# Cross-attention and a mixture of 64 experts: narrow products in the last two chunks, with one chunk's weight columns read from a table

### What is the reference?

```python
def _mlp(x, gw, uw, dw):
    return jax.nn.silu(x @ gw.T) * (x @ uw.T) @ dw.T
B, S, _ = hidden_states.shape          # 32, 128
x = hidden_states.reshape(B * S, H)    # H = 128
rw = _route(x, gate_w, gate_bias)      # 64 weights a token, 8 of them not zero
expert_out = jax.vmap(lambda gw_, uw_, dw_: _mlp(x, gw_, uw_, dw_))(Wg, Wu, Wd)
routed = jnp.einsum('eth,te->th', expert_out, rw)
shared = _mlp(x, Sg, Su, Sd)
out = (routed + shared).reshape(B, S, H)
```

### Which lines change?

In chunk 7 (c = 6) every product of the routed blocks is made in four parts of 128 tokens, each with its own three matmuls and weight loads. In chunk 8 (c = 7) likewise; there the first weight column of the up and the down products is read into a register of TensorE from a table in SBUF, anew for each part. The table holds 128 times the block's number, and is loaded once at the start. TensorE's loop over chunks 2 to 8 becomes three: chunks 2 to 6, chunk 7, chunk 8. The shared blocks and the other engines' work stay as they were.

```diff
+        tab_s = sb("tab_s", [1, RB], I32)
...
+            sp.dma_start(tab_s[:, :], table).then_inc(s_tab, 16)
...
+            pe.wait_ge(s_tab, 16)
...
-            with pe.Fori(1, NC) as c:
-                for k in range(RS):
-                    gate_and_up(c * RB + k, c, k, RR + k)
-                    down(c * RB + k - 2, k, RR - 2 + k, stop=k == 1)
-                    if k == 0:
-                        expand(c, 0)
-                for r in range(RR):
-                    routed(c, r)
-                y_transpose(c - 1)
+            def tile_product(out, base, block, a, b, start, stop, looked_up):
+
+                for p in range(CB):
+                    at = slice(p * T, (p + 1) * T)
+                    first = block * 128
+                    if looked_up:
+                        first = t.value_load(tab_s[0:1, block:block + 1], min_val=0, max_val=(RB - 1) * 128)
+                    cols = bass.ds(base + first, 128)
+                    t.matmul(out[:, at], w_hi[:, cols], a[:, at], start=start and (stop or p == 0), stop=False,
+                             skip_group_check=not stop)
+                    t.matmul(out[:, at], w_hi[:, cols], b[:, at], start=False, stop=False, skip_group_check=not stop)
+                    ins = t.matmul(out[:, at], w_lo[:, cols], a[:, at], start=False, stop=stop,
+                                   skip_group_check=not stop)
+                return ins
+
+            def tile_gate_and_up(n, c, k, block, looked_up):
+                wait(pe, s_sg, n - 1)
+                wait(pe, s_gup, n - 1)
+                tok = bass.ds(c * CT, CT)
+                a, b = x2t_hi[:, tok], x2t_lo[:, tok]
+                tile_product(bank(k % 2), 0, block, a, b, True, True, False).then_inc(s_g, 1)
+                tile_product(bank(2 + k % 2), WC, block, a, b, True, True, looked_up).then_inc(s_u, 1)
+
+            def tile_down(n, k, block, looked_up, start=False, stop=False):
+                wait(pe, s_hl, n + 1)
+                tile_product(bank(6), 2 * WC, block, h_hi[:, k % 2, :], h_lo[:, k % 2, :], start, stop,
+                             looked_up).then_inc(s_d, 1)
+
+            def tile_routed(c, r, looked_up):
+                n = c * RB
+                tile_gate_and_up(n + (RS + r), c, r, r, looked_up)
+                if r % SB == 2 and r // SB + 1 < NS:
+                    expand(c, r // SB + 1)
+                if r == 0:
+                    wait(pe, s_yc, c)
+                tile_down(n + r, r, RR + r if r < RS else r - RS, looked_up, start=r == 0)
+
+            for first, last, tiles, looked_up in ((1, 6, False, False), (6, 7, True, False), (7, 8, True, True)):
+                with pe.Fori(first, last) as c:
+                    for k in range(RS):
+                        gate_and_up(c * RB + k, c, k, RR + k)
+                        down(c * RB + k - 2, k, RR - 2 + k, stop=k == 1)
+                        if k == 0:
+                            expand(c, 0)
+                    for r in range(RR):
+                        if tiles:
+                            tile_routed(c, r, looked_up)
+                        else:
+                            routed(c, r)
+                    y_transpose(c - 1)
```

More of the change, by code:

```diff
@@ L60, in build @@
 def build(nc, x, ctx_in, mask, wq, wk, wv, wo, bq, bk, bv, bo, gate_w, gate_b,
-          w_all, consts, sel, onehot, out):
+          w_all, consts, sel, onehot, table, out):
     ctx = ExitStack()
@@ L166, in build @@
         s_oh = sem("onehot_loaded")
+        s_tab = sem("table_loaded")
         s_sel = sem("selectors_loaded")
@@ L1178, in _ @@
             pe.wait_ge(s_oh, 16)
+            pe.wait_ge(s_tab, 16)
             def split_product(out, w_at, a, b, start, stop):
-                t.matmul(out, w_hi[:, w_at], a, start=start, stop=False)
-                t.matmul(out, w_hi[:, w_at], b, start=False, stop=False)
-                return t.matmul(out, w_lo[:, w_at], a, start=False, stop=stop)
+                one = start and stop
+                t.matmul(out, w_hi[:, w_at], a, start=start, stop=False, skip_group_check=not one)
+                t.matmul(out, w_hi[:, w_at], b, start=False, stop=False, skip_group_check=not one)
+                return t.matmul(out, w_lo[:, w_at], a, start=False, stop=stop, skip_group_check=not one)
             def gate_and_up(n, c, k, block):
@@ L1290 @@
         "w_all": w_all, "consts": consts, "sel": sel, "onehot": onehot,
+        "table": 128 * np.arange(RB, dtype=np.int32)[None],
     }
```

### What did one profiled run look like?

The page is one execution under the profiler, slowest core; times in us unless marked ns, Lnnn a source line. Parts: engine busy times, 40 slices in busy tenths (PEclk is TensorE's granted clock), DMA queues, the critical chain, the costliest instruction groups (busy, mean ns, idle before and its releaser), DMA issues.

```text
span 1112.0 us, 25062 instructions
## 1 busy us (share of the span) xinstructions
PE 1041.8 (94%) x8112; PEld 492.1 (44%) x8112; DVE 757.8 (68%) x1424; ACT 608.8 (55%) x1085; POOL 598.3 (54%) x657
## 2 busy tenths in 40 slices
PE   5888988988997899999999999999999999999997
PEld 3555555555554333344444444344444444434443
DVE  2467767767677876666666766666676676666665
ACT  4555555555455545555555555555555555555554
POOL 6156456456413455555555555555555555555554
PEclk9999989989899999999999999999999999999999
DMA  4022121121000000000000000000000000000000
GB/s 128 11 65 56 52 62 53 50 62 53 14 3 1 1 1 1 1 1 1 10 0 0 9 0 0 0 9 0 0 9 0 0 0 9 0 0 9 0 0 19
DMA packets 22651, 19.21 MB, mean 17 GB/s; under 512 B 2001, under 2 KB 21457, under 8 KB 22609
## 3 DMA queue, kind: packets, MB, share of 16 engines
q1 hardware_dynamic: 22608, 18.65, 5.9%
HBM read 16.55 MB, written 2.10 MB: 17 GB/s over the span
## 4 chain that ended last, share of the span: by engine, by line
PE 61%; DVE 3%; ACT 2%; POOL 2%; issue 1%; POOLq 0%; DVEq 0%; ACTq 0%
PE ps L1182 21%; PE ps L1184 19%; PE ps L1183 19%; POOL k_st L444 2%; DVE p_s L873 1%; DVE p_s L879 1%; ACT q_st L638 1%; DVE p_s L884 1%; ACT p_s L633 0%; PE ps L1197 0%; PE ps L1209 0%; DVE score L751 0%; ACT L556 0%; DVE rwcat L812 0%; DVE top_b L766 0%
## 5 line engine op out<-in xcount | busy, mean ns | idle before, releaser
L444 POOL TENSOR_TENSOR k_st<-p_s,q_st 128x512 f16<-128x512 f32 x368 | 427.8, 1162 | 350.6 <-ACT q_st L638 264.3
L873 DVE TENSOR_TENSOR p_s<-p_s,ps 128x512 f32<-128x512 f32 x368 | 253.0, 688 | 216.3 <-PE ps L1184 205.7
L633 ACT ACTIVATE p_s<-ps 128x512 f32<-128x512 f32 x368 | 219.6, 597 | 329.8 <-PE ps L1184 329.8
L1182 PE MATMUL ps<-x2t_hi,w_hi 128*128 (+1 forms) x736 | 279.7, 380 | 2.3 <-ACT rwt L562 1.2
L1183 PE MATMUL ps<-x2t_lo,w_hi 128*128 (+1 forms) x736 | 279.7, 380 | 0.0
L1184 PE MATMUL ps<-x2t_hi,w_lo 128*128 (+1 forms) x736 | 279.6, 380 | 0.0
L884 DVE TENSOR_TENSOR p_s<-p_s,ps 128x512 f32<-128x512 f32 x352 | 241.8, 687 | 15.0 <-DVE p_s L873 0.2
L638 ACT ACTIVATE q_st<-p_s 128x512 f16<-128x512 f32 x368 | 228.8, 622 | 7.9 <-DVE p_s L884 7.6
L1182 PE MATMUL ps<-q_st,w_hi 128*128 128x512 f16 x368 | 142.0, 386 | 14.0 <-POOL k_st L444 13.9
L1184 PE MATMUL ps<-q_st,w_lo 128*128 128x512 f16 x368 | 139.6, 379 | 0.0
L1183 PE MATMUL ps<-k_st,w_hi 128*128 128x512 f16 x368 | 139.6, 379 | 0.0
(11 more groups left out here) (129 smaller groups left out, 1054.3 us busy)
## 6 DMA issues: line engine op xcount, KB each, us to landing
w_in<-w_all_dram SPq DMA_DIRECT2D x48, 184.0 KB, 2.3
x_in<-x_dram SPq DMA_DIRECT2D x8, 256.0 KB, 3.1
cnt<-ctx_dram SPq DMA_DIRECT2D x8, 256.0 KB, 2.8
m_in<-mask_dram SPq DMA_DIRECT2D x8, 256.0 KB, 2.9
out_dram<-xn SPq DMA_DIRECT2D x8, 256.0 KB, 2.3
sel_s<-sel_dram SPq DMA_DIRECT2D x1, 512.0 KB, 6.6
onehot_s<-onehot_dram SPq DMA_DIRECT2D x1, 128.0 KB, 6.4
cst<-consts_dram SPq DMA_DIRECT2D x1, 98.0 KB, 3.1
```

The lines of the kernel that those rows point to most:

```text
L444: g.tensor_tensor(h_lo[:, k % 2, :], h_f[:, k % 2, :], h_hi[:, k % 2, :], ALU.subtract).then_inc(s_hl, 1)
L633: a.activation(sg[:, k % 2, :], bank(k % 2), ACT.Silu).then_inc(s_sg, 1)
L873: v.tensor_tensor(gu[:, k % 2, :], sg[:, k % 2, :], bank(2 + k % 2), ALU.mult).then_inc(s_gup, 1)
L1182: t.matmul(out, w_hi[:, w_at], a, start=start, stop=False)
```

### How long did it take before?

| | before |
|---|---|
| median of 2 runs | 1120.22 us (1115.29 to 1125.15) |
| profiled execution, its time / its span | 1113.78 / 1112.0 us |
| PE busy, of the span | 1041.8 us (94%), 8112 matmuls |
| PE weight loads busy | 492.1 us (44%), 8112 |
| DVE, ACT, POOL busy | 757.8 (68%), 608.8 (55%), 598.3 us (54%) |
| mean granted TensorE clock | 0.985 |
| chain that ended last: PE's products in the expert stage | 21% + 19% + 19% of the span |
| DMA of the weights, issue to landing | 2.3 us (median of 48) |

### What happened to the run time?

Slower: a run takes 21.9% more time than it did.

The changed kernel takes 1361.08 us (median of 2 runs, 1358.25 to 1363.9) against 1120.22 us before: a ratio of 1.2187 with a 95% interval of 1.2051 to 1.2324. It is slower by some 241 us. The profiled execution took 1363.9 us, its span is 1362.1 us.

The account below looks back on a forecast made before the run. The prediction took TensorE, with its queue and sequencer, to bound the expert stage. It summed 1120 + 9 (narrow matmuls) + 162 (reads) = 1291 us, with some waits of other engines 1300 us, range 1170 to 1580.

Parts of the forecast that it names:

- The bound: Expert stage: TensorE sets the time, busy 90.53 of 91 us of a chunk; what its queue or sequencer gains, the kernel gains.
- The narrow products nearly free: Chunks 7 and 8: 1,584 narrow matmuls at 57 ns replace 396 wide ones, weight loads hidden; about 4.5 us more each.
- Waits of the other engines: Whole kernel: some waits of the other engines raise the summed 1291 us to 1300 us.
- The size of a read: Chunk 8, 352 reads: 0.6 us each plus 0.03 us register operation, 0.46 us beyond the matmuls, 162 us in all.
- Nothing is issued ahead of the reads, since each address is needed at once: Chunk 8, up and down products: the sequencer cannot issue ahead of the 352 reads, as each address is needed at once.
- The case for no slowdown: Chunk 8: reads take under 0.14 us or run ahead of TensorE's queue, giving 1129 us; within 2% had chance 0.06.

Follow-up runs that it names:

- fixed columns: Changed kernel with chunk 8's narrow products kept but their weight columns fixed, so no register is read from the table: 1127.47 us, ratio 1.0031 to the kernel before.

### Why the prediction held, and where its sizes missed

The main cause of the measured outcome is the 352 reads of a register from SBUF by TensorE's sequencer in chunk 8, with the bound check and the address arithmetic that follow each: one part (three matmuls on 128 tokens) took 0.88 us, of which the matmuls need 0.17. With the reads taken out and the narrow products left in, the kernel took 1127.5 us against 1361.1; chunk 8 fell from 330.3 to 95.0 us.

The prediction said 1300 us (1170 to 1580), and 1361 was measured. The mechanism, reads and register work that the matmuls don't cover, was right in the main. That the number came as near as it did is partly luck, since two wrong sizes offset each other. Point by point:

- *The bound.* It was said that TensorE sets the time of the expert stage, and what its sequencer gains the kernel gains. This held: the other engines waited with it in chunk 8, VectorE busy for 16.5 us of 91 and not for 62.1.
- *The narrow products nearly free.* It was argued from selector matmuls of the attention stage, 57 ns a pair, that 1,584 narrow matmuls cost 4.5 us more a chunk than 396 wide ones. The direction held: 1.3 us a chunk, in chunk 7 and, without the reads, in chunk 8. The size was too large, 9 us for both chunks against 2.6. The pace in place was 55.8 ns and not 57, which makes 1,584 x (55.8 - 54.2) ns = 2.5 us. The chunk before had 93.7 us for some 90 us of matmuls, so that a part of the 2.5 us probably went where TensorE had waited anyway; no run tested this.
- *Waits of the other engines.* Some 9 us were added for them. In chunk 8 of the changed kernel TensorE's matmuls idled for 4.1 us on GpSimd, against 0.4 us with fixed columns; the rest of this term didn't show.
- *The size of a read.* No row before had a read, and 0.6 us was taken between 0.03 and 2.3, with 0.03 us for register work: 0.46 us beyond the matmuls for each, 162 us. Measured were 0.67 us for each, 235 us. This is the term that was mis-sized most, in two ways that partly cancelled: a period of 0.63 us was taken for a part, and 0.88 was measured. The read is 0.30 us, half of what was taken; the register work was taken as one instruction of 0.03 us and is four that last 0.25 us together, with gaps and the handing over of the matmuls 0.58 us. With all reads made and their values left unused (1272.0 us), read and check cost 0.44 us a part beyond fixed columns, and the address arithmetic the other 0.23 us.
- *Nothing is issued ahead of the reads, since each address is needed at once.* The outcome held and the reason didn't: a read that no matmul needs still cost 0.44 us with its check. Nor does TensorE stand idle for the whole of a read: with one read for twelve matmuls (1135.9 us, chunk 8 111.4 us) a part of the 0.88 us was hidden, and a read cost only 0.19 us.
- *The case for no slowdown,* 1129 us with the reads hidden behind the matmuls, would have needed less than 0.14 us for a read. Nothing like it was seen with the reads in place. The kernel comes near that time when the reads are gone from the loop: 1128.7 us with a single read ahead of the loops and the weight addresses still worked out from its register, beside 1125.2 us for the kernel before on the same chip.

The Trainium skill, "DMA: Bandwidth & Descriptors", section "Latency and other measured facts", puts the floor of `tensor_load` at about 600 ns. Here the same kind of instruction took 294 ns at the least and 299 ns in the median, from SBUF; the measurement decides. The sum with 0.6 us came near the total only because the work around the read, 0.58 us where 0.03 was taken, made up for it.

The lowered clock isn't the cause, though it adds a little. In chunk 8's first parts, at 2.4 GHz, the parts were as far apart as later at 1.2. The chain that ended last of the changed kernel, in order of time, at full clock (three matmuls a part, the later ones 0.06 us):

```profile
1031.58 0.23 PE ps L1252
1031.81 0.06 PE ps L1254
1031.86 0.06 PE ps L1255
1031.92 0.54 issue
1032.46 0.23 PE ps L1252
```

and at the lower level (the later matmuls 0.11 us):

```profile
1151.05 0.28 PE ps L1252
1151.33 0.11 PE ps L1254
1151.44 0.11 PE ps L1255
1151.55 0.38 issue
1151.93 0.28 PE ps L1252
```

Both are 0.88 us from part to part: there, slower matmuls only fill what was idle. The gate product is twelve matmuls with no read among them, and what slows it is probably hidden less. The starts of the first, the second and the last routed block of chunk 8 (timeline, PE) show what it comes to:

```profile
1027.33 0.22 PE L1252 MATMUL ps<-x2t_hi,w_hi 128*128 128x128 f16 x1
...
1034.55 0.31 PE L1252 MATMUL ps<-x2t_hi,w_hi 128*128 128x128 f16 x1
...
1345.78 0.31 PE L1252 MATMUL ps<-x2t_hi,w_hi 128*128 128x128 f16 x1
```

The first block, nearly all of it at full clock, took 7.22 us, and the 42 after it 7.41 us each in the mean. By this one block at full clock, an estimate, the lowered clock accounts for some 8 of the 235 us. It was TensorE's idleness that came first, and the clock fell after it; the matmuls have the slower pace from about 1033.6 us on. The windows view ahead of the fall (length, busy us and count of PE, PEld, DVE, ACT, POOL, then granted clock):

```profile
1028.00:1033.00 5.00, 2.03 (x21) 1.08 (x18) 1.48 (x3) 1.32 (x3) 2.27 (x2) 1.00 0.00 0
```

### What carries over to other kernels?

A register that is read from SBUF inside a stream of matmuls is paid for in sequencer time, about 0.9 us a part here with its check, its addresses and the handing over of three matmuls, and it pays to ask how much TensorE work lies between two reads: 0.17 us of it left 0.67 us bare for each read, 0.67 us of it left 0.19. So read once and reuse, or derive addresses by arithmetic from one register, which cost 0.02 us a product while the sequencer had time to spare. Splitting a 512-column matmul in four with a weight load each is close to free at full clock, 1.3 us on a chunk of 93.7 us here; count the instructions that the split multiplies rather than the columns.

### What did the runs show of the hardware that was not expected?

- Short sequencer instructions cost more than they last: dropping two of 46 and 32 ns, with the weight addresses made constants, shortened a part by 0.23 us where the sequencer was the bottleneck.
- The sequencer hands matmuls to TensorE ahead of time and goes on with its own work while they run: with one read for twelve matmuls a read began at 1062.1 us, when the last matmul ahead of it had yet to start at 1062.66. But it handed over nothing past the read until that was done, whether or not anything used the value: an unused read with its check cost 0.44 us a part.
- The same code in the attention stage takes different times from execution to execution, and the granted clock differs with them. From 200 to 300 us it was 0.91 in the kernel before and 0.85 in the changed one, and in the kernel with a single read ahead of the loops also 0.85, whose chunk 7 ended at 1024.0 us against 1012.5 us with fixed columns. Of what was changed only the load of the table lies ahead of it, and the kernel with fixed columns, at 0.91, has that load too. The 11.9 us by which the changed kernel was late at the end of chunk 6 was all but there where the expert stage begins: its first matmul with the routing weights starts at 342.7 us in the trace before and at 354.5 us in the changed one. So it arose in the attention stage, probably in stretches like this one, and the spread of 15 us among the 19 runs of the kernel before is probably of the same kind; a few microseconds in an expert chunk are better read from the marks of its start and end than from the whole time.
